# A graph network kernel: VectorE clears the banks of the overlapped sums, TensorE without zero and filler products

**Trace summary.** The page is one execution under the profiler, slowest core; times in us unless marked ns, Lnnn a source line. Parts: engine busy times, 40 slices in busy tenths (PEclk is TensorE's granted clock), DMA queues, the critical chain, the costliest instruction groups (busy, mean ns, idle before and its releaser), DMA issues.

```text
span 4904.5 us, 94185 instructions
## 1 busy us (share of the span) xinstructions
PE 3819.1 (78%) x23223; PEld 2668.6 (54%) x23224; DVE 2669.4 (54%) x4792; ACT 1634.9 (33%) x3392; POOL 3445.9 (70%) x3576
## 2 busy tenths in 40 slices
PE   4698888888888888888887777777677775677457
PEld 3455555555555555556654444444466765667456
DVE  7787777777777777756821101111255552455267
ACT  4433333333333333334532222222222222222266
POOL 1677777777777777773167777777777777777763
PEclk8798898988899999889899889889888886788689
DMA  5333233233323222212222222222355553555364
GB/s 150 100 81 81 80 80 81 80 80 81 81 80 81 62 53 53 52 52 60 61 88 85 80 80 84 81 82 82 122 174 185 185 182 124 167 181 180 103 239 158
DMA packets 316317, 514.09 MB, mean 105 GB/s; under 512 B 73350, under 2 KB 231737, under 8 KB 300189
## 3 DMA queue, kind: packets, MB, share of 16 engines
q1 hardware_dynamic: 209245, 286.59, 18.3%
q0 software_dynamic: 106944, 226.05, 15.5%
HBM read 331.72 MB, written 180.64 MB: 104 GB/s over the span
## 4 chain that ended last, share of the span: by engine, by line
POOL 65%; issue 24%; PE 5%; DVE 3%; DMA 2%; POOLq 1%; ACT 1%; SPq 1%; DVEq 0%; ACTq 0%
POOL rows_by_src L698 34%; POOL sb_ring L668 31%; PE ps L1764 2%; PE ps L1582 1%; DMA rows_by_src<-sb_cf 1%; PE ps L1784 0%; PE ps L1776 0%; DMA rows_by_src<-sb_ring,sb_idxslot 0%; POOL sb_oh L683 0%; DVE sb_stepE L975 0%; PE ps L1722 0%; POOLq L154 0%; DVE sb_smalls L954 0%; ACT sb_ring L737 0%; DVE sb_H L1351 0%
## 5 line engine op out<-in xcount | busy, mean ns | idle before, releaser
L698 POOL DMA_INDIRECT rows_by_src<-sb_ring,sb_idxslot x1664 | 1700.8, 1022 | 557.2 <-issue 503.4
L668 POOL DMA_INDIRECT sb_ring<-msg_table,sb_idxslot x1664 | 1583.8, 952 | 515.5 <-issue 504.2
L1582 PE MATMUL ps<-sb_zeros_b 128*128 128x512 bf16 x5760 | 1553.7, 421 | 102.9 <-issue 102.9
L1582 PEld LDWEIGHTS ps<-sb_zeros_b 128*128 128x128 bf16 x5760 | 582.7, 106 | 762.7 <-issue 327.2
L1722 PE MATMUL ps<-sb_H,sb_oh 128*128 x3520 | 606.5, 334 | 437.2 <-ACT ps L875 257.5
L1722 PEld LDWEIGHTS ps<-sb_H,sb_oh 128*128 128x128 f32 x3520 | 563.3, 243 | 534.6 <-issue 517.8
L1364 DVE TENSOR_SCALAR sb_oh<-sb_oh,sb_cf 128x512 f32<-128x512 bf16 x440 | 206.7, 497 | 1101.6 <-PE ps L1722 993.6
L797 ACT CAST sb_counts<-ps 54x512 bf16<-54x512 f32 x440 | 254.3, 578 | 1306.7 <-PE ps L1604 1290.7
L881 ACT CAST sb_ring<-sb_skeyE 128x4 f32 (+1 forms) x416 | 82.2, 198 | 1598.5 <-DMA rows_by_src<-sb_ring,sb_idxslot 1596.4
L1590 PEld LDWEIGHTS ps<-sb_ring,sb_oh 128*128 128x128 f32 x3520 | 509.5, 203 | 155.8 <-issue 91.2
L1590 PE MATMUL ps<-sb_ring,sb_oh 128*128 x3520 | 533.8, 294 | 38.8 <-SPq L482 38.3
(11 more groups left out here) (238 smaller groups left out, 4378.7 us busy)
## 6 DMA issues: line engine op xcount, KB each, us to landing
sb_stepE<-rows_by_src SPq DMA_DIRECT2D x110, 1088.0 KB
sb_oh<-step_targets SPq DMA_DIRECT2D x110, 512.0 KB, 3.9
rows_by_src<-sb_cf SPq DMA_DIRECT2D x588, 68.0 KB
sb_ring<-msg_table,sb_idxslot POOLq DMA_INDIRECT x1664
rows_by_src<-sb_ring,sb_idxslot POOLq DMA_INDIRECT x1664
sb_ring<-rows_by_src SPq DMA_DIRECT2D x15, 1088.0 KB, 5.1
msg_table<-sb_oh SPq DMA_DIRECT2D x14, 448.0 KB, 3.2
sb_oh<-in_x SPq DMA_DIRECT2D x49, 128.0 KB, 2.2
```

The costliest lines, as they stand in the source:

```text
L668: pool.indirect_dma_start(out=ring[:, r * G + q, 0:F], out_offset=None, in_=table_d[:, :], in_offset=bass.IndirectOffsetOnAxis(ap=idxslot[ ...
L698: pool.indirect_dma_start(out=rows_d[:, :], out_offset=bass.IndirectOffsetOnAxis(ap=idxslot[:, h, g * G + q:g * G + q + 1], axis=0), in_=r ...
L1582: mm(o, zeros_b[:, 0:P], zeros_b[:, :], start=False, stop=True, skip_group_check=True)
```

**Old kernel.**

| what | value |
|---|---|
| time, median of 3 | 4902.44 us |
| the profiled execution's own time, and its span | 4906.83 us, 4904.5 us |
| PE busy | 3819.1 us (78%) |
| DVE busy | 2669.4 us (54%) |
| ACT busy | 1634.9 us (33%) |
| POOL busy | 3445.9 us (70%) |
| mean granted TensorE clock, share of full speed | 0.874 |

**Reference program.**

```python
def reference(x, src, dst, edge_type_9, ...):
    h = jnp.maximum(_layernorm(x), 0.0)
    # layer 0: messages summed by dst, then a GRU cell on all nodes
    msg = h[src] @ W_msg.T + b_msg + edge_embed[clip(edge_type_9, 0, 8)]
    messages = segment_sum(msg, dst, num_segments=12500)
    x = x + _gru_cell(messages, h, W_ih, W_hh, b_ih, b_hh)
    h = jnp.maximum(_layernorm(x), 0.0)
    # layer 1: rows h[dst] summed by src, then two linear layers with a batch norm between
    agg = segment_sum(h[dst], src, num_segments=12500)
    t = ((1.0 + eps) * h + agg) @ W1.T + b1
    t = relu((t - mean(t)) * rsqrt(var(t) + 1e-5) * gamma + beta)
    return x + (t @ W2.T + b2)
```

**Change tried.** VectorE clears each bank of an overlapped sum after its add: the clear of group g stands behind the add of group g+1, and the last one of a chunk behind the next chunk's first keys or at the end. The add counts on a semaphore of its own (`sum_added`), and TensorE's wait on `bank_free` is now released by the clear. The product of zeros that opened each bank is gone, all four key products accumulate, and the four banks are cleared once ahead of the first sum. `keep_warm`, with its 8 products per group in layer 0 and 10 per group of early picks, is gone.

```diff
-FILL_0, FILL_1 = 8, 10
...
                 dve.wait_ge(S("sum_done"), n + 1)
-                wait(dve, "bank_free", n)
+                wait(dve, "sum_added", n)
                 yb = Y[:, ds(offs[g], 512)]
-                vs.tensor_tensor(yb, yb, bank(GPC + g), ALU.add).then_inc(S("bank_free"), 1)
+                vs.tensor_tensor(yb, yb, bank(GPC + g), ALU.add).then_inc(S("sum_added"), 1)
+
+            def sum_clear(n, g):
+
+                dve.wait_ge(S("sum_added"), n + 1)
+                vs.memset(bank(GPC + g), 0.0).then_inc(S("bank_free"), 1)
 
             def picks_and_sums(j, k, sums, first):
                 offs = [group_offsets(s, sumrow, (regs, regs_o)[i]) for i, (s, h) in enumerate(sums)]
                 layer1_pick(j, k)
+                if first == 0:
+                    for g in range(GPC):
+                        m = vs.memset(bank(GPC + g), 0.0)
+                    m.then_inc(S("sum_banks_clear"), 1)
                 for i, (s, h) in enumerate(sums):
                     for g in range(GPC):
                         sum_keys(s, h, g)
                         if i:
                             sum_add(sums[0][0], g, offs[0])
+                            if g:
+                                sum_clear(sums[0][0] * GPC + g - 1, g - 1)
                 for g in range(GPC if sums else 0):
+                    if g == 0 and len(sums) > 1:
+                        sum_clear(sums[0][0] * GPC + GPC - 1, GPC - 1)
                     sum_add(sums[-1][0], g, offs[-1])
+                    if g:
+                        sum_clear(sums[-1][0] * GPC + g - 1, g - 1)
+                if sums:
+                    sum_clear(sums[-1][0] * GPC + GPC - 1, GPC - 1)
...
-            def keep_warm(o, count):
-
-                for _ in range(count):
-                    mm(o, zeros_b[:, 0:P], zeros_b[:, :], start=False, stop=True, skip_group_check=True)
-
...
                     pe.wait_ge(S("agg_zero"), n + 1)
-                    keep_warm(bank(1 + g), FILL_0)
                     wait_tiles("tiles_in", n)
...
-            def picks(j, k, alone=True):
+            def picks(j, k):
...
-                    if alone:
-                        keep_warm(bank(7), FILL_1)
                     wait_tiles("bank_clear", n)
...
                     wait(pe, "bank_free", (s - 1) * GPC + g + 1)
-                    mm(bank(GPC + g)[:, P:], zeros_b[:, 0:P], zeros_b[:, P:], start=True, stop=True)
                     for q in range(G):
                         o = bank(GPC + g)[:, 0:P] if q == 0 else ps[:, GPC + g, ds(rel(g, q), P)]
                         m = mm(o, srows[h][:, g * G + q, 0:F], skeys[g][:, q * P:(q + 1) * P],
-                               start=q == 0, stop=True, skip_group_check=True)
+                               start=False, stop=True, skip_group_check=True)
                     m.then_inc(S("sum_done"), 1)
 
             def picks_and_sums(j, k, sums, first):
-                picks(j, k, alone=first == "alone")
+                picks(j, k)
+                if first == 0:
+                    pe.wait_ge(S("sum_banks_clear"), 1)
                 for s, h in sums:
                     overlapped_sum(s, h)
```

More of the change, by code:

```diff
@@ L370, in pick_loop @@
         def pick_loop(engine, body):
-            alone = min(p[0] for p in PICK_PHASES if p[3])
             for a, b, s0, n in PICK_PHASES:
@@ L376, in pair @@
                         sums = [((j - a) * 4 + s0 + i, (s0 + i) % 2) for i in range(2 * k, min(2 * k + 2, n))] if n else []
-                        body(j, k, sums, s0 if j is a and k == 0 and s0 in FIRST_C else "alone" if b <= alone else None)
+                        body(j, k, sums, s0 if j is a and k == 0 and s0 in FIRST_C else None)
                 if b - a == 1:
```

**Effect.** Run time went up by 0.79%.

The changed kernel took 4940.95 us, median of 8 runs (4934.48 to 4949.85), against 4902.26 us for the kernel before in 8 runs (4899.14 to 4906.88): a ratio of 1.0079, 95% interval 1.0068 to 1.0090, so slower by 38.7 us. The profiled execution has a span of 4941.4 us, 36.9 us more than before.

What follows compares the result with a forecast made beforehand. GpSimd was taken to set the pace in both edge stages; of 25 to 45 us from a longer loop the ring absorbs most, leaving 8 us of loss against 3 us of gain elsewhere: 4908 us, range 4885 to 4950.

Steps and rivals of the forecast that it cites:

- a change within 0.2%: Whole kernel: a time within 0.2% of the kernel before, given a chance of 0.42.
- a loss: Whole kernel: slower than the kernel before by over 0.2%, given a chance of 0.38.
- a fixed pace for GpSimd: Overlapped sums and picks: scatters with issue take 1.38 us each, about 15 or 20.8 us per half turn.
- The loop's length: VectorE and TensorE loop, overlapped stage: grows some 2.5 us, ending 0.5 to 1 us over GpSimd's pace per half turn.
- the 2 us of room in each half turn: Overlapped stage: TensorE's 83.8 us wait for cleared pick banks over some 41 half turns leaves 1 to 2 us each.
- The estimate of a clear at 0.5 us: VectorE's clear of one bank, eight added to the loop: 0.5 us each, from ScalarE's 589 ns over the same bank.
- four gaps of 0.20 us: VectorE's gaps between adds, 0.20 us each: the last four clears fill part of them.
- The ring of moved rows: Overlapped stage: eight moved groups, full at each pass's start, absorb most of 25 to 45 us.
- The zero products give back little: TensorE, overlapped stage: products of 0.34 us each give back little, most running while VectorE is the later one.
- Layer 0 without fillers: Layer 0 edge stage: GpSimd's gathers set the pace; TensorE's other products keep up at a lower granted clock.
- The predicted gain of some microseconds at the stage's end: End of layer 0's edge stage: at most a few microseconds, as the last groups no longer stand behind fillers.

**Why the range held and the mechanism did not.**

The direction of the net effect was right (some loss from the clears, little from the fillers), and 4940.95 us lies inside 4885 to 4950. But the forecast of 4908 us was 33 us too low, a change within 0.2% was held likelier (0.42) than a loss (0.38), and the loss came by another way than the one that was summed. That the range holds it is luck.

- **Main cause.** GpSimd bounds the overlapped stage, and its scatters got longer, because the clears changed when VectorE makes keys. A scatter that begins under keys with an add behind them ends 0.84 us behind the keys' end instead of after 0.97 us. The changed kernel's clears moved the keys from 1.20 to about 1.76 us apart, longer than the 1.27 us between scatters, so the scatter behind a held one begins under the next keys and is held again, by 0.49 us. Holds of this kind (over 0.1 us, an add right behind the keys) rose from 12 to 94, of 0.41 us in the mean: 38.6 us in place of 3.6. The scatters' durations in sum rose by less, from 1700.8 to 1732.2 us: 35.0 us from these holds and 6.7 us from a median scatter of 971 ns in place of 967, whose cause is open, less 10.3 us for other, mostly longer holds that became fewer. With the clears alone and all filler products kept, the kernel took 4942.31 us against 4912.23 us for the kernel before on the same chip, a ratio of 1.0071; the whole change has 1.0079. There the median scatter stayed at 967 ns, and the scatters' sum grew by 30.2 us by holds alone. With clears of half a bank the keys came 1.50 us apart, 75 such holds took 0.22 us in the mean, and the ratio was 1.0012.
- **The step that failed: a fixed pace for GpSimd.** The sum took 1.38 us per scatter as GpSimd's own and asked only whether the loop of one-hots, picks, keys, sums and adds would grow beyond it. GpSimd's pace depends on which VectorE operations it meets and in what rhythm. The row of 1074 ns per scatter in the overlapped stage, against 967 ns for the median scatter, was the sign of it ahead of the change, and it was read as a constant. The kernel before with only an unused memset of 0.39 us between add and keys, which no bank waited for, had 142 such holds of 38.4 us in all: the spacing alone brings them. Its ratio was only 1.0023, as holds of over 1 us shrank there by 24.2 us (61.9 to 37.7); why they did not in the changed kernel (55.2 us) stays open, so the number of these holds alone does not give the time.
- **The loop's length.** Predicted to come out 0.5 to 1 us over GpSimd's pace per half turn. It did not: GpSimd's wait for moved rows rose only from 53.8 to 57.2 us, and from 3600 to 4500 us TensorE still waited 27.5 us for cleared pick banks, 83.8 before, so some 0.7 us of the 2 us of room in each half turn was left. The estimate of a clear at 0.5 us was right (485 ns). The sum built on it was not exact: eight of 0.5 us less four gaps of 0.20 us are 3.2 us, where 2.5 us was taken. The room was small, though: with the same clears put behind the last add, holds with an add behind fell to 7, but that wait rose to 149.4 us and the kernel took 4971.3 us. So there are two limits, the holds and the loop's length, and the order of the change stays below the second while paying the first.
- **The ring of moved rows would absorb most of it.** By the room that was left in the loop it had little to absorb, and it did not absorb the 92.2 us by which GpSimd's wait grew when the clears stood behind the last add. It can't absorb what makes GpSimd itself slow, since that engine is the one that bounds the stage.
- **The zero products give back little.** Nothing speaks against this: the kernel with the clears alone lacks them too and is slower by 30 us. No run takes them out alone. That they lay off the path is argued: TensorE's picks wait for VectorE's one-hots for 213.9 us of 900 (141.7 before).
- **Layer 0 without fillers.** The pace was predicted to hold, and did: gathers stayed at 756.6 us per 1000 while TensorE's row products went from 296 to 430 ns as the granted clock fell from 0.90 to 0.54. The predicted gain of some microseconds at the stage's end was not there: the cell stage began 7.1 us later, of which the last gather, at 2247.4 us against 2242.3, has 5.0 us (4.3 us are the gathers' own durations, 1583.8 to 1588.1 us in sum, which no filler explains; see the last section), and the products behind it at the low clock 2.1 us (the eight row products of the last group took 2.07 us, 1.36 before). The fillers had hardly been in the way: the last group's products began 4.36 us behind the last gather's start, and 4.59 us before. Without fillers and with nothing else changed the kernel took 4916.53 us against 4912.23 us, a ratio of 1.0008 whose interval, 0.9997 to 1.0018, includes no difference.

On the cause of the hold, the Trainium skill's page "SBUF — State Buffer", in its section "Who interferes with whom", says that a VectorE instruction with two SBUF inputs contends with a GpSimd instruction that reads SBUF, and one with at most one does not, outside the modes that use both of VectorE's ports. The trace agrees for keys and adds: keys, with both inputs in SBUF, hold scatters, whose offsets are read from `sb_idxslot`; adds, with one input from a bank, and clears of a bank held none. The one-hots (`tensor_scalar`), with a single SBUF input, held 72 scatters by 0.2 us each in the kernel before, which fits the rule only if they ran in such a mode, and no run here shows whether they did. The same section infers that `tensor_tensor` leaves descriptor generation alone. Here the GpSimd instruction that issues the DMA was longer by 0.49 us a time; whether the reading of the offsets or the making of descriptors was held, no run tells.

**What to carry to other kernels.**

Where GpSimd issues indirect DMAs back to back and bounds a stage, price a VectorE change by what it does to the rhythm: operations with two SBUF inputs that return at an interval longer than the DMAs' own (1.27 us here) hold one DMA each time, by the interval less that period. The runs show it for intervals of 1.50 to 1.78 us; at 1.20 us few were held. Then take the sum over all DMAs, not only over these holds: with the unused memset 34.8 us more of them came to 17.4 us, since others shrank. Look at the mean duration of the bounding engine's instruction beside its median (1074 and 967 ns here) before taking it as a constant; a busy engine without idle time may still be waiting inside its instructions. Fillers that kept the clock up were worth nothing that could be measured here (ratio 1.0008 without them), in stages where TensorE has room at the lower clock.

**What was not expected of the hardware.**

- The held scatter ends 0.84 us behind the key operation, so nearly its whole 0.97 us follows the release; one-hots and four keys in a row, at the head of each half turn, hold a scatter by up to 2.65 us. That cost is in the kernel before too: its scatters spent 89.8 us beyond their median in 134 holds, 61.9 us of it in 33 of over 1 us.
- A memset into a bank (485 ns) held no scatter: of 98 that began under one in the changed kernel, 96 took the usual time, and the other two ran on into the one-hots behind it. Under a memset into SBUF (0.39 us for 400 columns) only three came, and none was held.
- The chain of waits of the changed kernel gives POOL 49%, PE 13% and DVE 9%, where the kernel before had 65%, 5% and 3%, though GpSimd had hardly any idle time but its issue in the overlapped stage of both. So the chain's shares did not tell what bounds the stage; the sum of GpSimd's durations and waits did. A likely reason, not shown, is that a scatter released just as GpSimd came to it leads the chain over to the other engines.
- The median indirect DMA takes 944 and 967 ns (gather, scatter) in the kernel before and with the clears alone, and 947 and 971 ns in the other six profiles, fillers or not. Over 3328 of them that is some 11 to 12 us between two profiles, as large as the effects of many changes, and no run here tells what sets it.
